# Residual rows of the merged stage: requested from ScalarE's queue at the end of a turn, in place of the sync engine's

## Chip, cores and metric

The kernel runs on one core of a Trainium2 chip. The metric is the device time of one execution in microseconds (us), as the median of several runs. Compute engines are TensorE (PE), VectorE (DVE), ScalarE (ACT) and GpSimd (POOL); the sync engine (SP) only waits and requests DMA transfers. ScalarE can request transfers too. The requests of SP and those of ScalarE go through two separate queues onto the same 16 DMA engines.

## The reference

Two blocks are added to x (8 batches of 512 tokens, 1024 features), each behind a gate:

```python
x = x + tanh(g_xattn[0]) * mlstm(layernorm(x), ctx, ctx, Wi, bi, Wf, bf, ln_scale)
x = x + tanh(g_ffn[0]) * ffn(layernorm(x), router_w, gate_w, up_w, down_w, shared_gate_w, shared_up_w, shared_down_w)
```

`mlstm` has 16 heads of 64. Its gates are computed from q, k and v together; the decay matrix D comes from cumulated log-sigmoids and a running maximum; then C = (q k^T / 8) * D is divided by max(|row sum|, exp(-max)), multiplied by v, and normalized per head. `ffn` is a mixture of 16 experts of width 512, top 2, with renormalized weights, plus a shared expert of width 1024. All is float32.

## The kernel before

The 4096 tokens are cut into 32 chunks of 128 rows, 4 chunks to a batch. `mix_block` is the merged stage: in it the mLSTM, the router and half of the shared expert are computed chunk by chunk. `ffn_block` follows; there the routed experts and the other half of the shared expert are computed tile by tile, and the results are joined. The change touches `mix_block` alone.

The order inside `mix_block` is written out by hand. `TURN` is a list of steps such as "A4" or "R1" (a letter for the stage, a digit for the part), and `OFFSET` says for which chunk each letter works in a turn, counted from the turn's own. Every engine walks through the same list and executes those steps for which it has a function; so the position of a step sets only its place among the steps of the same engine. Engines meet through semaphores. One turn is made for each chunk: four for the first batch, a loop over the batches 1 to 6 with four turns in its body, and seven turns at the end, the last three of which only finish old chunks.

What matters around the change, by engine:

- SP, in the order of a turn before: D1 (L330, copies a chunk of x into spare rows of `mid_y`, DRAM to DRAM), A4 (L366 the decay rows out to `mid_s_row`, L369 and L375 the gate row out and back as the broadcast `gbd`, in two halves), E2 (L392, normalized rows out to `mid_xn`), F1 (L385, broadcast load of `qs_t` in two halves; not for the first chunk of a batch), J1 (L397, the finished rows of chunk c-2 out to `mid_z`), R1 (L337, the residual rows of chunk c into the same slot of `x1`), X1 (L326, the input rows of a chunk four further on). L337 first waits for `z_out`, that is until the write of L397 has landed, since `x1` has two slots. X1 waits for `q_rdy`, which VectorE's L673 gives.
- ScalarE: T1 (L536, load of `ctx_t`) and A1 (L559, load of `ctx_v`) are requested from its queue. Later in the turn come F2 (L542, exponential on `qs_t`), A9 (L579, sixteen exponentials on `gbd`), E3 (L606), Q2 (L531, copy of the transposed queries out of `p_tr`), C1 (L600, square), Q3 (L531 again). The next turn begins with U1 (L612, tanh on `p_g`), H1 (L618) and A3 (L562).
- VectorE: E1 (L794) adds the residual rows in `x1` to the mixer's output, early in the turn after R1.
- TensorE: L898 makes the transposes of four kinds into one PSUM tile `p_tr`, so that a transpose waits until the copy before it has been taken out. The last step of a turn is Q3.

In the profile, `x` and `x1` both appear as `x` (numbers are left out of names), so `x<-in_x` is L326 or L337. A turn takes about 37 us.

Of the kernel before, what the change touches and what calls it, by code (L numbers as in the profile page):

```python
# [11 lines left out]
P = 128  # L12
B, S, D = 8, 512, 1024
T = B * S
# [4 lines left out]
CPB = S // P  # L19
# [9 lines left out]
PIECES = 12  # L29
# [6 lines left out]
def ge(eng, sem, n):  # L36

    if isinstance(n, int) and n <= 0:
        return
    eng.wait_ge(sem, n)  # L40
# [32 lines left out]
def mix_block(nc, t, keep):  # L73
# [3 lines left out]
    with ExitStack() as ctx:  # L77
        def sb(name, shape, dt=f32):
            return ctx.enter_context(nc.sbuf_tensor(name, shape, dt))
# [4 lines left out]
        def sem(name):  # L84
            return ctx.enter_context(nc.semaphore(name))
# [30 lines left out]
        x1 = sb("x1", [P, 2, D])  # L116
# [47 lines left out]
        x1_in = [sem(f"x1_in{n}") for n in range(2)]  # L164
        z_out = [sem(f"z_out{n}") for n in range(2)]
# [3 lines left out]
        w_hi_rdy, w_split = sem("w_hi_rdy"), sem("w_split")  # L169
# [24 lines left out]
        x_rows = t["x"].rearrange("(c p) d -> c p d", p=P)  # L194
# [12 lines left out]

        TURN = ("U1", "K7", "K8", "A2", "D1", "H1", "B0", "A3", "P1", "E1", "Y1", "A4", "E2", "A1", "B1", "Y2", "B2",
                "Y3", "W1", "F1", "A5", "T1", "J1", "Y4", "N1", "B3", "A6", "L1", "W2", "A7", "N2", "G1", "W3", "W4",
                "R1", "F2", "A9", "A8", "S1", "B4", "Q1", "E3", "G2", "Q2", "G3", "G4", "G5", "G6", "C1", "F3", "C2",  # L210
                "W5", "X1", "E4", "Q3", "W6")
        OFFSET = {"X": 3, "L": 2, "Q": 2, "T": 2, "A": 1, "S": 1, "F": 1, "B": 0, "W": 0, "C": -1, "R": -1,
                  "D": -2, "E": -2, "N": -2, "G": -2, "P": 0, "K": -3, "U": -3, "H": -3, "Y": -3, "J": -3}
        AHEAD = (("T", 1, 0), ("L", 1, 0), ("Q", 1, 0), ("Q", 2, 0), ("Q", 3, 0), ("X", 1, 1), ("A", 1, 0),
# [3 lines left out]
        def schedule(eng, chain, stages, fori):  # L218

            def turn(b, j):  # L220
                for stage, part in TURN:
                    at = j + OFFSET[stage]
                    where = (b + at // CPB, at % CPB) if at // CPB else (b, at)
                    if isinstance(where[0], int) and not 0 <= where[0] < B:
                        continue
                    if stage in stages:
                        stages[stage](int(part), *where)

            for stage, part, j in AHEAD:
                if stage in stages:  # L230
                    stages[stage](part, 0, j)
            for j in range(CPB):
                turn(0, j)
            before = chain.n if chain else 0
            with fori(1, B - 1) as b:
                if chain:
                    chain.base = (b - 1) * chain.per
                for j in range(CPB):
                    turn(b, j)
                if chain:  # L240
                    assert chain.n - before == chain.per, (chain.n - before, chain.per)
            if chain:
                chain.base = (B - 3) * chain.per
            for j in range(CPB + 3):
                turn(B - 1, j)
# [76 lines left out]
        def _(sp):  # L322
# [6 lines left out]
                c = b * CPB + j  # L329
                sp.dma_start(y_spare[c], x_rows[c]).then_inc(fill_in, 16)  # L330

            def stage_r(part, b, j):
                c = b * CPB + j
                ge(sp, z_out[j % 2], 16 * (2 * b + j // 2))
                if isinstance(c, int) and c < 2:
                    sp.wait_ge(w_split, PIECES - 1 + c)
                sp.dma_start(x1[:, j % 2, :], x_rows[c]).then_inc(x1_in[j % 2], 16)  # L337

            def piece_in(p):
                slot, done = w_slot[wp_slot(p)], wp_in[wp_slot(p)]  # L340
                ge(sp, w_split, wp_last(p) + 1)
                if p < GUP:
                    rows = slice(p * P, (p + 1) * P)
                    sp.dma_start(slot[:, 0:FE], t["sg"][rows, 0:FE]).then_inc(done, 16)
                    sp.dma_start(slot[:, FE:D], t["su"][rows, 0:FE]).then_inc(done, 16)
                else:
                    rows = slice((p - GUP) * P, (p - GUP + 1) * P)
                    sp.dma_start(slot, t["sd"][rows, :]).then_inc(done, 16)
# [68 lines left out]
            def stage_p(part, b, j):  # L417
                if turn_is_first(b, j):
                    load_scales()

            schedule(sp, None, {"P": stage_p, "X": stage_x, "R": stage_r, "W": stage_w, "A": stage_a, "D": stage_d,
                                "F": stage_f, "E": stage_e, "J": stage_j}, sp.Fori)

            for n in range(2):
# [81 lines left out]
        def _(act):  # L506
# [17 lines left out]
            def stage_q(part, b, j):  # L524
                c = b * CPB + j
                if part > 1:
# [3 lines left out]
                    act.wait_ge(q_ps, 2 * c + n + 1)  # L530
                    nc.scalar.activation(q_t[:, j % 2, 4 * n:4 * n + 4, :], p_tr[:, :, :], ACT.Copy).then_inc(q_sb, 1)  # L531

            def stage_t(part, b, j):
                c = b * CPB + j
                ge(act, sc_ps, NG * (c - 1))
                nc.scalar.dma_start(ctx_t[:, j % 2], t["ctx_t"][c]).then_inc(ct_in[j % 2], 16)  # L536
# [77 lines left out]
            def stage_h(part, b, j):  # L614
# [2 lines left out]
                ge(act, y_ps, 2 * c)  # L617
                nc.scalar.activation(ht[:, 0, :, :], p_tr[:, :, :], ACT.Copy).then_inc(hh_sb, 1)  # L618

            schedule(act, None, {"T": stage_t, "P": stage_p, "W": stage_w, "Q": stage_q, "F": stage_f, "N": stage_n, "A": stage_a, "B": stage_b, "C": stage_c, "E": stage_e,  # L620
                                 "U": stage_u, "H": stage_h}, act.Fori)

        @block.vector
# [906 lines left out]
def build(nc, t):  # L1530
    f32 = mybir.dt.float32
    with ExitStack() as ctx:

        shapes = {"ident": [P, P], "iota_e": [P, NE], "hot_acc": [P, NE], "tgf": [P, 1],
                  "eidx": [P, 2 * NCH], "rank": [P, 2 * NCH], "wts": [P, 2 * NCH]}
        t["s_row"] = nc.dram_tensor("mid_s_row", (NH, P), f32, kind="Internal").ap()
        keep = {n: ctx.enter_context(nc.sbuf_tensor(n, s, f32)) for n, s in shapes.items()}
        mix_block(nc, t, keep)
        ffn_block(nc, t, keep)
# [44 lines left out]
```

## Time and profile before

| what | value |
| --- | --- |
| median of 3 runs | 3195.69 us (3191.82 to 3200.87) |
| profiled execution | 3198.88 us |
| span of that execution, first to last instruction | 3197.3 us |
| TensorE busy | 2980.9 us, 93% |
| VectorE busy | 1645.7 us, 51% |
| ScalarE busy | 1013.3 us, 32% |
| GpSimd busy | 583.4 us, 18% |
| mean granted TensorE clock | 0.969 |

Busy times are of the whole span. The merged stage takes roughly the first 1300 us, and a share over the whole span hides it; so the rows below are cut to its steady part or to single turns. A wait is the idle time of an engine in front of an instruction, with the instruction that released it. A landing time runs from the issue of a request to its completion.

### The profile page before, as it was taken

Reading aid. Unit: us, or ns where it says so; the run is one execution under the profiler, and the core shown is the slowest. Engines: PE = TensorE matmul, PEld = TensorE weight load, DVE = VectorE, ACT = ScalarE, POOL = GpSimd, SP = SyncE. Lnnn points to the kernel's source line nnn. Section 1 sums busy time; section 2 is a strip of 40 time slices with the busy share of each in tenths; the row PEclk is TensorE's granted clock in tenths of the full one; section 3 lists DMA queues with packets and bytes.
Section 4 is the critical chain, followed back from the end, with each engine's and each line's share of the span. In section 5 each row is a group of like instructions: output and inputs, shape, how many; then the busy total and the mean of one; then the engine's idle time right before and its main releaser. Section 6 shows DMA issues by size and latency. Waiting matters only on the chain.

```text
span 3197.3 us, 50406 instructions
## 1 busy us (share of the span) xinstructions
PE 2980.9 (93%) x17262; PEld 2458.6 (77%) x17263; DVE 1645.7 (51%) x3107; ACT 1013.3 (32%) x1916; POOL 583.4 (18%) x572
## 2 busy tenths in 40 slices
PE   4799899999888998699999999999999999999999
PEld 3677777777777776588888888888888888888887
DVE  4777777777777774333333333333333334444444
ACT  4434334433443431233333333333333331111111
POOL 1333333233233332100000000000000001111111
PEclk8799999999999999899999999999999999999999
DMA  6444444444444441533324433333333224444444
GB/s 194 150 142 146 133 127 139 134 140 152 134 145 133 130 127 48 204 135 138 128 96 171 153 141 135 138 138 137 128 142 124 97 108 164 138 157 138 157 139 150
DMA packets 205736, 441.93 MB, mean 138 GB/s; under 512 B 86784, under 2 KB 87680, under 8 KB 205056
## 3 DMA queue, kind: packets, MB, share of 16 engines
q1 hardware_dynamic: 110544, 333.62, 30.2%
q0 software_dynamic: 24400, 72.96, 6.9%
q10 hardware_dynamic: 70656, 33.56, 4.1%
q8 instruction: 82, 1.34, 0.2%
q14 instruction: 54, 0.44, 0.1%
HBM read 350.72 MB, written 107.18 MB: 143 GB/s over the span
## 4 chain that ended last, share of the span: by engine, by line
PE 57%; DVE 1%; ACT 1%; DMA 1%; issue 0%; ACTq 0%; SPq 0%; DVEq 0%; POOLq 0%
PE p_g_b L1510 18%; PE p_up_b L1510 18%; PE p_y_b L1498 16%; PE p_x_b L1478 3%; PE p_h_b L1485 1%; DVE w_lo_b L1348 1%; ACT w_hi_b L1291 1%; DMA xg_b<-mid_xn,idx_b 0%; ACTq L1149 0%; DMA xg_b<-mid_xn 0%; DMA idx_b<-mid_lists 0%; ACT w_hi_b L1298 0%; ACTq L1134 0%; DVE sg_b L1376 0%; DVE r_b L1404 0%
## 5 line engine op out<-in xcount | busy, mean ns | idle before, releaser
L1510 PE MATMUL p_g_b<-w_hi_b,xt_hi_b 128*128 128x512 f32 x840 | 339.6, 404 | 18.9 <-DVE w_lo_b L1348 17.0
L1364 DVE TENSOR_TENSOR ht_lo_b<-p_h_b,ht_hi_b 128x512 fp32r<-128x512 f32 x105 | 72.6, 691 | 541.4 <-ACT ht_hi_b L1303 541.4
L1498 PE MATMUL p_y_b<-w_hi_b,ht_hi_b 128*128 128x512 f32 x840 | 336.8, 401 | 1.9 <-DVE ht_lo_b L1364 1.9
L1510 PE MATMUL p_up_b<-w_lo_b,xt_hi_b 128*128 128x512 f32 x840 | 329.1, 392 | 0.0
L1510 PE MATMUL p_g_b<-w_hi_b,xt_lo_b 128*128 128x512 f32 x840 | 328.8, 391 | 0.0
L1510 PE MATMUL p_up_b<-w_hi_b,xt_lo_b 128*128 128x512 f32 x840 | 328.6, 391 | 0.0
L1510 PE MATMUL p_up_b<-w_hi_b,xt_hi_b 128*128 128x512 f32 x840 | 328.2, 391 | 0.0
L1498 PE MATMUL p_y_b<-w_hi_b,ht_lo_b 128*128 128x512 f32 x840 | 328.1, 391 | 0.0
L1498 PE MATMUL p_y_b<-w_lo_b,ht_hi_b 128*128 128x512 f32 x840 | 327.7, 390 | 0.0
L1510 PE MATMUL p_g_b<-w_lo_b,xt_hi_b 128*128 128x512 f32 x840 | 327.1, 389 | 0.0
L1376 DVE SCALAR_TENSOR_TENSOR sg_b<-th_b,p_g_b 128x512 f32<-128x512 f32 x105 | 72.2, 688 | 490.9 <-ACT th_b L1333 490.9
L1348 DVE TENSOR_TENSOR w_lo_b<-stage_b,w_hi_b 128x1024 fp32r<-128x1024 f32 x204 | 234.7, 1221 | 108.8 <-ACT w_hi_b L1298 66.9
L1303 ACT ACTIVATE ht_hi_b<-p_h_b 128x512 fp32r<-128x512 f32 x105 | 62.9, 599 | 565.0 <-PE p_h_b L1485 349.8
L961 PE MATMUL p_g<-w_hi,xt 128*128 128x512 f32 x512 | 225.0, 439 | 4.1 <-issue 4.1
L1333 ACT ACTIVATE th_b<-p_g_b 128x512 f32<-128x512 f32 x105 | 63.3, 603 | 517.2 <-PE p_up_b L1510 517.2
L1241 POOL DMA_INDIRECT xg_b<-mid_xn,idx_b x73 | 72.1, 987 | 833.3 <-PE p_x_b L1478 808.6
L961 PE MATMUL p_up<-w_hi,xt 128*128 128x512 f32 x512 | 213.7, 417 | 0.0
L1510 PEld LDWEIGHTS p_g_b<-w_hi_b,xt_hi_b 128*128 128x128 f32 x840 | 158.3, 188 | 54.3 <-DVE w_lo_b L1348 19.0
L1510 PEld LDWEIGHTS p_g_b<-w_lo_b,xt_hi_b 128*128 128x128 f32 x840 | 158.0, 188 | 34.4
L1510 PEld LDWEIGHTS p_g_b<-w_hi_b,xt_lo_b 128*128 128x128 f32 x840 | 158.1, 188 | 34.3
L1510 PEld LDWEIGHTS p_up_b<-w_lo_b,xt_hi_b 128*128 128x128 f32 x840 | 157.9, 188 | 34.3
L1510 PEld LDWEIGHTS p_up_b<-w_hi_b,xt_lo_b 128*128 128x128 f32 x840 | 157.9, 188 | 34.0
(222 smaller groups left out, 5713.0 us busy)
## 6 DMA issues: line engine op xcount, KB each, us to landing
mid_y<-y_b SPq DMA_DIRECT2D x73, 512.0 KB, 3.2
x<-in_x SPq DMA_DIRECT2D x64, 512.0 KB, 3.8
gbd<-mid_g_row SPq DMA_DIRECT2D x64, 512.0 KB, 5.6
stage_b<-in_eg SPq DMA_DIRECT2D x16, 2048.0 KB
stage_b<-in_eu SPq DMA_DIRECT2D x16, 2048.0 KB, 15.2
stage_b<-in_ed SPq DMA_DIRECT2D x16, 2048.0 KB, 19.3
mid_y<-in_x SPq DMA_DIRECT2D x34, 512.0 KB, 5.5
ctx_t<-in_ctx_t ACTq DMA_DIRECT2D x32, 512.0 KB, 3.5
```

Source lines behind the costliest of these rows:

```text
L961: last = nc.tensor.matmul(out[:, :], xt[:, a, k, :], w[:, k, o:o + FE], start=(k == 0 and m == 0), stop=(k == KD - 1 and m == 2))
L1241: nc.gpsimd.indirect_dma_start(out=xg[:, :], out_offset=None, in_=t["xn"], in_offset=bass.IndirectOffsetOnAxis(ap=idx[:, :], axis=0)).then ...
L1291: nc.scalar.activation(w_hi[:, p, :], stage[:, p, :], ACT.Copy).then_inc(gu_hi, 1)
L1303: nc.scalar.activation(ht_hi[:, :, :], p_h[:, :, :], ACT.Copy).then_inc(ht_hi_rdy, 1)
L1333: nc.scalar.activation(th[:, :], p_g[:, :], ACT.Tanh, scale=0.5).then_inc(tanh_rdy, 1)
L1348: nc.vector.tensor_tensor(w_lo[:, p, :], stage[:, p, :], w_hi[:, p, :].bitcast(f32), ALU.subtract).then_inc(sem_lo, 1)
L1364: nc.vector.tensor_tensor(ht_lo[:, :, :], p_h[:, :, :], ht_hi[:, :, :].bitcast(f32), ALU.subtract).then_inc(ht_rdy, 1)
L1376: nc.vector.scalar_tensor_tensor(out=sg[:, :], in0=th[:, :], scalar=1.0, in1=p_g[:, :], op0=ALU.add, op1=ALU.mult).then_inc(silu_step, 1)
L1478: last = nc.tensor.transpose(p_x[k // 4][:, k % 4, :], xg[:, k * P:(k + 1) * P], ident[:, :])
L1485: last = nc.tensor.transpose(p_h[:, k, :], h[:, k * P:(k + 1) * P], ident[:, :])
L1498: last = nc.tensor.matmul(p_y[n][:, :], a[:, k, :], b[:, GUP + k, w], start=(k == 0 and m == 0), stop=(k == FE // P - 1 and m == 2))
L1510: mm = nc.tensor.matmul(out[:, :], a[:, k, :], w[:, k, o:o + FE], start=(k == 0 and m == 0), stop=(k == KD - 1 and m == 2))
```

## The change

Step R1 moves in two ways. In `TURN` it goes from the place between W4 and F2 to the very end of the list. And its function moves from SP to ScalarE: the same wait on `z_out`, the same wait on `w_split` for the first two chunks, the same transfer of 512 KB, requested from ScalarE's queue. SP's order in a turn is then D1, A4, E2, F1, J1, X1. ScalarE's ends with Q3, R1.

```diff
                 "Y3", "W1", "F1", "A5", "T1", "J1", "Y4", "N1", "B3", "A6", "L1", "W2", "A7", "N2", "G1", "W3", "W4",
-                "R1", "F2", "A9", "A8", "S1", "B4", "Q1", "E3", "G2", "Q2", "G3", "G4", "G5", "G6", "C1", "F3", "C2",
-                "W5", "X1", "E4", "Q3", "W6")
+                "F2", "A9", "A8", "S1", "B4", "Q1", "E3", "G2", "Q2", "G3", "G4", "G5", "G6", "C1", "F3", "C2",
+                "W5", "X1", "E4", "Q3", "W6", "R1")
...
-            def stage_r(part, b, j):
-                c = b * CPB + j
-                ge(sp, z_out[j % 2], 16 * (2 * b + j // 2))
-                if isinstance(c, int) and c < 2:
-                    sp.wait_ge(w_split, PIECES - 1 + c)
-                sp.dma_start(x1[:, j % 2, :], x_rows[c]).then_inc(x1_in[j % 2], 16)
...
+            def stage_r(part, b, j):
+                c = b * CPB + j
+                ge(act, z_out[j % 2], 16 * (2 * b + j // 2))
+                if isinstance(c, int) and c < 2:
+                    act.wait_ge(w_split, PIECES - 1 + c)
+                nc.scalar.dma_start(x1[:, j % 2, :], x_rows[c]).then_inc(x1_in[j % 2], 16)
```

"R" is taken out of the list of stages that SP's `schedule` gets, and put into ScalarE's.

## Rows read from the trace of the kernel before

**Rows 1.** Busy time by stretch: length, PE, PEld, DVE, ACT, POOL, PEclk, DMA, GB/s

```profile
130.00:1160.00 1030.00, 935.72 (x7282) 766.21 (x7281) 779.80 (x1852) 413.19 (x975) 339.90 (x242) 0.96 0.44 136
```

**Rows 2.** Waits of PE, 160 to 1160 us: total us, times, longest

```profile
PE p_tr L898 <- ACT q_t L531: 47.9, 20, 4.1
```

**Rows 3.** Waits of ACT, same stretch

```profile
ACT qs_t L542 <- DMA qs_t<-mid_s_row: 152.2, 20, 9.4
...
ACT th L612 <- PE p_up L961: 85.9, 27, 6.0
```

**Rows 4.** Timeline of one turn: start us, us, engine, line [idle before <-releaser]

```profile
719.06 0.81 DVE L673 TENSOR_SCALAR q<-x,mv,rs 128x1024 f32<-128x1024 f32 x1
...
725.05 1.06 ACT L542 ACTIVATE qs_t<-qs_t 128x1024 f32<-128x1024 f32 x1 [8.22 <-DMA qs_t<-mid_s_row]
...
731.42 0.66 PE L898 MATMUL p_tr<-ident,q 128*128 128x128 f32 x4 [2.98 <-ACT q_t L531]
...
736.45 0.60 ACT L612 ACTIVATE th<-p_g 128x512 f32<-128x512 f32 x1 [3.66 <-PE p_up L961]
...
743.12 1.20 DVE L794 TENSOR_TENSOR x<-x,sq 128x1024 f32<-128x1024 f32 x1
```

**Rows 5.** Waits of SP's queue, 160 to 1160 us

```profile
SPq L366 <- DVE rows L709: 430.1, 21, 22.5
SPq L337 <- DMA mid_z<-x: 196.6, 27, 8.3
```

**Rows 6.** Timeline of SP in the same turn

```profile
718.15 0.68 SPq L397 DMA_DIRECT2D mid_z<-x  x1
726.16 0.36 SPq L337 DMA_DIRECT2D x<-in_x  x1
726.78 0.35 SPq L326 DMA_DIRECT2D x<-in_x  x1
```

**Rows 7.** Waits of DVE, 160 to 1160 us, the largest of seventeen

```profile
DVE var L777 <- ACT sq L600: 70.2, 27, 4.4
```

**Rows 8.** Busy time by stretch within that turn, columns as in rows 1

```profile
720.00:724.00 4.00, 4.00 (x24) 3.38 (x24) 2.89 (x14) 0.00 (x0) 2.18 (x2) 1.00 1.04 354
...
732.00:737.00 5.00, 5.00 (x37) 3.75 (x39) 2.58 (x11) 1.34 (x3) 2.96 (x2) 0.66 0.02 5
```

**Rows 9.** Landing of the two `gbd` loads (L375), turn at 750, then turn at 715

```profile
DMA to landing us min/median/max: 3.8/5.7/7.6
...
DMA to landing us min/median/max: 4.9/5.3/5.7
```

**Rows 10.** Landings: L385 (`qs_t`), L337, L397 in the stage; L397 from 1180 on

```profile
DMA to landing us min/median/max: 5.7/7.3/8.5
...
DMA to landing us min/median/max: 3.3/3.7/3.8
...
DMA to landing us min/median/max: 6.5/8.0/8.9
...
DMA to landing us min/median/max: 2.6/2.6/2.6
```

**Rows 11.** ScalarE's load of `ctx_t`: ns of issue min/median/max, and landing

```profile
L536 ACTq DMA_DIRECT2D ctx_t<-in_ctx_t x26: 345/351/374, 185.2 to 1122.8; - x26
...
DMA to landing us min/median/max: 3.1/3.4/9.1
```

**Rows 12.** Timeline, the turn with the shortest idle time before L612

```profile
1142.20 0.60 ACT L531 ACTIVATE q_t<-p_tr 128x512 f32<-128x512 f32 x1
1144.91 0.60 ACT L612 ACTIVATE th<-p_g 128x512 f32<-128x512 f32 x1 [2.11 <-PE p_up L961]
...
1151.76 1.21 DVE L794 TENSOR_TENSOR x<-x,sq 128x1024 f32<-128x1024 f32 x1
```

**Rows 13.** Timeline, the first residual load and its use

```profile
100.76 0.33 SPq L337 DMA_DIRECT2D x<-in_x  x1
...
107.33 1.20 DVE L794 TENSOR_TENSOR x<-x,sq 128x1024 f32<-128x1024 f32 x1
```

More of the change, by code:

```diff
@@ L419, in stage_p @@
                     load_scales()
-            schedule(sp, None, {"P": stage_p, "X": stage_x, "R": stage_r, "W": stage_w, "A": stage_a, "D": stage_d,
+            schedule(sp, None, {"P": stage_p, "X": stage_x, "W": stage_w, "A": stage_a, "D": stage_d,
                                 "F": stage_f, "E": stage_e, "J": stage_j}, sp.Fori)
@@ L618, in stage_h @@
                 nc.scalar.activation(ht[:, 0, :, :], p_tr[:, :, :], ACT.Copy).then_inc(hh_sb, 1)
-            schedule(act, None, {"T": stage_t, "P": stage_p, "W": stage_w, "Q": stage_q, "F": stage_f, "N": stage_n, "A": stage_a, "B": stage_b, "C": stage_c, "E": stage_e,
+            schedule(act, None, {"R": stage_r, "T": stage_t, "P": stage_p, "W": stage_w, "Q": stage_q, "F": stage_f, "N": stage_n, "A": stage_a, "B": stage_b, "C": stage_c, "E": stage_e,
                                  "U": stage_u, "H": stage_h}, act.Fori)
```

## The prediction, made before the changed kernel ran

> **What bounds the kernel now.** I read the busy time by stage first, then who waits for whom on each engine inside the merged stage, then one turn in order of time. The table by stage says where the change can act: the steady part of the merged stage, 130 to 1160 us, holds 935.7 us of TensorE work in 1030 us [rows 1]. TensorE is the bound, and its waits there are short: the largest is 47.9 us in 20 waits of the transposes (L898) for ScalarE's copy of the transposed queries (L531) [rows 2]. Where that hole comes from stands in ScalarE's own waits: L542, the exponential on `qs_t`, stands 152.2 us in 20 waits, 7.6 each, for the broadcast load of `qs_t` [rows 3]. One turn of some 37 us shows the chain [rows 4]: L542 starts at 725.05 after 8.22 us idle, the sixteen exponentials of L579 and the copy L531 stand behind it, and TensorE's next transposes start at 731.42 after 2.98 us idle, released by L531. What makes `qs_t` land later costs TensorE that much in each such turn. What ends elsewhere costs nothing until it reaches TensorE.
>
> **What the change removes from SP.** SP stands 196.6 us in 27 waits at L337, 7.3 us a turn, until the write of the finished rows (L397) has landed; then it requests the residual rows [rows 5]. In the turn shown the write is issued at 718.15, the residual load at 726.16, and behind it the load of the next input rows at 726.78 (L326) and, 0.6 us later, the copy into the spare rows (L330) [rows 6]. After that SP has nothing to do until the next turn: its largest wait is 430.1 us in 21 waits at L366 for VectorE's `rows` [rows 5], some 20 us each. The 7.3 us taken away become longer waiting there. The broadcast loads of `gbd` and `qs_t` (L375, L385) are issued ahead of the place where SP was held, so they don't move. And nobody waits for the two requests that are set free: VectorE, which reads the input rows, has seventeen rows of waits in the stage, none of them for a DMA; the largest is L777 for ScalarE [rows 7]. Gain from SP: 0.
>
> **What starts earlier, and beside which traffic.** L326 needs the previous input rows to be used up. VectorE's L673 does that from 719.06 to 719.87 [rows 4], so L326 can go out near 720 and L330 0.6 us behind it, some 6.5 us earlier than now. That is the one thing that the change lets loose near the critical chain, since `qs_t` lands only at 725.05. The DMA engines are full then: share 1.04 from 720 to 724 [rows 8]. Two bounds for what the freed 1 MB does to `qs_t`. If one queue takes its requests in the order of issue, 0: `qs_t` and the write are ahead on the same SP queue. If they share, the nearest row is the turn at 750, where ScalarE's `ctx_t` load of 512 KB goes out in the middle of the `gbd` pair: the later half of `gbd` lands after 7.6 us, against 5.7 us in the turn at 715 [rows 9], so 1.9 us for the neighbour. That row is of two different queues. Within one queue the rows speak for order. The residual load takes 3.3 to 3.8 us in all 27 turns although 1 MB follows it 0.6 and 1.2 us later. And in the last turns, with no `gbd` and `qs_t` ahead, the write takes 2.6 us in place of 6.5 to 8.9 [rows 10]: its 8 us are the backlog ahead of it. I take 0, by the rows of one queue, and keep 1.9 us a turn as the other end.
>
> The Trainium skill (DMA: Bandwidth & Descriptors, Queues, rings and completion order) says that the descriptors of one ring are consumed in ring order, while a DMA engine takes turns between queue rows. By the first half the freed requests cost `qs_t` nothing; by the second a load moved to ScalarE's row no longer stands behind SP's traffic but shares with it. The trace agrees as far as the 3.8 us and the 7.6 us above go.
>
> **What is added to ScalarE.** Each of 32 turns gets one wait and one request, behind the second copy L531. The price is that of `ctx_t` on the same queue, 345 to 374 ns for the same 512 KB [rows 11]; with the register steps for address and wait value I estimate 0.5 us, and take twice the 374 ns, 0.75 us, as the upper bound. Does the wait hold? The write had landed by 726.16 [rows 6], and the copy ends at 732.8 (L612's start less its idle time, 736.45 - 3.66 [rows 4]): no, with 6 us to spare. Queued behind it on ScalarE is L612, the tanh of the next turn. It waits for TensorE's `p_up` in all 27 turns, 85.9 us together, 3.2 us each [rows 3], and 2.11 us where the gap is tightest, in the turn at 1142 [rows 12]. 0.75 fits into 2.11. Cost 0; without that cover it would be 0.75 us in 27 turns, 20 us.
>
> **When the residual rows are there.** They are requested at the turn's end now and used by L794 in the next turn. In the turn shown: copy done at 732.8, request out near 733.4, landing 3.3 to 3.8 us later as now [rows 10], so 737, and L794 starts at 743.12 [rows 4]. In the tight turn the copy ends at 1142.80 and L794 starts at 1151.76 [rows 12]: 8.96 us, less 0.6 and 3.8, leaves 4.5. The DMA engines are idle by then, share 0.02 from 732 to 737 [rows 8]. The ends are the fastest and the slowest landing of `ctx_t`, 3.1 and 9.1 us [rows 11]; the slow one, which is beside `gbd`, would be 0.7 us late. I take the quiet one: 0. In the first turn that has residual rows the load waits for a weight piece in the same slot: it is issued at 100.76 and used at 107.33 [rows 13], stays where it is, and ScalarE has nothing else to do then. The last three turns have no L531; the request follows the square L600, L612 waits there too, and I bound them at 3 x 0.75 us and take 0.
>
> **Sum.** Against the profiled execution's own 3198.9 us (span 3197.3): SP 0, freed requests 0, ScalarE 0, residual load 0. That execution is 3.2 us above the median of the three runs, which lie 9 us apart. The forecast is that median, 3196 us. Scatter: behind the 2.98 us hole the granted clock falls, mean 0.66 from 732 to 737 [rows 8], which is the 1.2 GHz level for 3.4 of 5 us and costs 1.7 us of TensorE work. A few such stretches falling elsewhere move the total by about 5 us; with half the spread of the runs on top this case's own range is 3185 to 3207.
>
> **The rivals.**
> - Slower, the freed requests press on `qs_t`. If they share, it lands 1.9 us later. It decides at once, without a threshold, since ScalarE waits for it in 20 turns and TensorE behind ScalarE in 20: 20 x 1.9 is 38 us, and up to 20 more half-clock stretches of 1.7 us make it 72. Time 3234 to 3268, most likely 3240. For it: the share of 1.04. Against it: one queue, and its landings above. Chance 0.08.
> - Slower, ScalarE's queue itself: a request that costs more than 2.1 us holds L612, or a landing above 8.4 us holds L794. At 0.75 us in 27 turns it gives 3216. Against it, both covers. Chance 0.04.
> - Faster, by traffic that I misjudge: SP is never held, and the residual load leaves the middle of the turn. If that took 0.7 us of the 2.4 us hole (47.9 / 20) in 20 turns, 14 us, and two half-clock stretches, it would be 3179. No wait in the rows names such a path. Chance 0.06.
> - The change doesn't do what it says, because the write hasn't landed at the turn's end and ScalarE stands there in SP's place. The write would need 14 us after its issue; it takes 8.9 at most [rows 10]. Chance 0.01, with the second rival's time.
> - No change: 0.81.
>
> About 0.3%, 9.6 us, is what a measurement of this kernel can tell from nothing; a little of the last case's scatter lies beyond it on each side: faster 0.08, same 0.79, slower 0.13. The range leaves out most of the first and third rival and nothing of the last case: 3185 to 3209.
>
> **What the changed profile would show.** Right: no wait of SP for `mid_z`, and L366's wait longer by about as much; the input rows issued 6 us earlier in the turn and landing later than now, behind the backlog; the residual load on ScalarE's queue landing in 3.3 to 3.8 us; L542's wait for `qs_t` still near 7.6 us and TensorE's for L531 near 2.4; L612 still released by `p_up`. Wrong: a median landing of `qs_t` above the present 7.3 us [rows 10], another releaser at L612, or VectorE's L794 waiting for a DMA.

## The result and the profile after

The changed kernel takes 3205.3 us (3191.96 to 3221.46, 20 runs), the kernel before 3194.45 us (3184.78 to 3208.93, 20 runs). The ratio is 1.0033 with a 95% interval of 1.0022 to 1.0044: slower by 10.5 us, 7 to 14. The forecast was 3196 us in a range of 3185 to 3209, with 0.79 on no change beyond 0.3% and 0.13 on slower. The time lies in the range. But the loss is real, and it lies just beyond the 9.6 us up to which the forecast called the outcome the same; by its likeliest case it should have been zero.

The profiled execution of the changed kernel was the fastest of its 20 (3191.96 us, span 3190.4). So its total shows no loss, and the trace has to be read place by place, against several others. The stage table first, columns as in rows 1:

```profile
130.00:1160.00 1030.00, 943.18 (x7367) 774.11 (x7366) 788.88 (x1861) 415.60 (x983) 342.38 (x244) 0.96 0.45 138
```

The waits from 160 to 1160 us, as in rows 2, 3 and 5 (total us, times, longest). The copy that was L531 is L524 now, and L531 is the residual load:

```profile
PE p_tr L898 <- ACT q_t L524: 44.2, 20, 4.3
PE p_tr L898 <- DVE th L858: 35.1, 27, 2.5
...
ACT qs_t L542 <- DMA qs_t<-mid_s_row: 148.5, 20, 9.4
...
ACT th L612 <- PE p_up L961: 81.1, 27, 4.4
...
SPq L359 <- DVE rows L709: 493.6, 21, 25.5
...
SPq L326 <- DVE q L673: 74.0, 26, 5.7
```

SP no longer waits for the write (196.6 us before). 63.5 us of that stand now at `rows`, 493.6 us against 430.1 [rows 5], and 74.0 us at L326, which before had nothing left to wait for. The wait for `qs_t` is 148.5 us against 152.2 [rows 3]; L612 is still released by `p_up`. Landings in the changed kernel: `qs_t`, the residual load on ScalarE's queue, the input rows (L326), the write:

```profile
DMA to landing us min/median/max: 5.7/7.1/9.3
...
DMA to landing us min/median/max: 3.1/3.3/5.2
...
DMA to landing us min/median/max: 3.9/5.5/8.8
...
DMA to landing us min/median/max: 6.7/7.9/9.5
```

`qs_t` and the write are where they were in this trace [rows 10]; the other traces with early input rows say something else of `qs_t`, which stands in the account of the prediction below. The residual load lands after 3.3 us in the median, 3.7 before, with a new maximum of 5.2 us in place of 3.8. The input rows land after 5.5 us in the median, 4.8 before. The wait that has grown most on TensorE is the one at L898 for VectorE's gated product L858. The same view of the kernel before, two rows that do not stand ahead of the prediction:

```profile
PE p_tr L898 <- DVE th L858: 29.5, 26, 1.2
...
PE p_tr L898 <- issue: 1.1, 1, 1.1
```

The second row is the same wait in the one turn that is left (at 213.14), where the view names no releaser. So 35.1 us stand against 30.6: 4.5 us more in total, and a longest wait of 2.5 us in place of 1.2. In time order, VectorE in the turn at 319 of the changed kernel, then in the same turn (at 323) of the kernel before:

```profile
317.62 0.21 DVE L842 TENSOR_SCALAR wts<-ew,wts 128x1 f32 x1
320.90 0.69 DVE L855 SCALAR_TENSOR_TENSOR th<-th,p_g 128x512 f32<-128x512 f32 x1 [3.06 <-issue]
```

```profile
319.93 0.21 DVE L842 TENSOR_SCALAR wts<-ew,wts 128x1 f32 x1
323.47 0.69 DVE L855 SCALAR_TENSOR_TENSOR th<-th,p_g 128x512 f32<-128x512 f32 x1 [3.33 <-ACT th L612]
```

In both VectorE is done early and then stands for 3 us. Before, the tanh L612 of ScalarE ends that. In the changed kernel L612 starts at 318.97 and ends at 319.57, and VectorE starts only at 320.90, with nothing that the profile knows as a reason: "issue". ScalarE's side of that turn, with the residual load in front:

```profile
315.19 0.60 ACT L524 ACTIVATE q_t<-p_tr 128x512 f32<-128x512 f32 x1 [0.41 <-PE p_tr L898]
315.33 0.34 ACTq L531 DMA_DIRECT2D x<-in_x  x1
318.97 0.60 ACT L612 ACTIVATE th<-p_g 128x512 f32<-128x512 f32 x1 [3.19 <-PE p_up L961]
```

What the DMA engines carry then is in the queue rows of the DMA view. First the changed kernel from 316.2 to 318.6, then its 318.6 to 319.4; then the kernel before, 318.6 to 321.2 and 321.2 to 322.0 (packets, MB, share of 16 engines):

```profile
q10 hardware_dynamic: 136, 0.50, 65.5%
q8 instruction: 1, 0.02, 5.0%
```

```profile
q10 hardware_dynamic: 3, 0.01, 5.3%
q14 instruction: 1, 0.01, 2.5%
```

```profile
q8 instruction: 1, 0.02, 3.0%
```

```profile
q14 instruction: 1, 0.01, 2.4%
```

q8 and q14 carry instructions. A turn is a quarter of the loop's body, and this turn is the first behind the jump back: the program has to be fetched anew. Before, the 16 KB packet of q8 has the DMA engines to itself and takes 1.2 us (3.0% of 16 engines in 2.6 us); the 8 KB packet of q14 starts 1.5 us before L612. In the changed kernel the residual load's 128 packets (q10) run at the same moment, the q8 packet takes 1.9 us (5.0% of 16 in 2.4 us), and the q14 packet starts only with L612.

No row says which engine a packet of q14 is for. But over the five turns behind a jump the distances fit VectorE. In the changed kernel that packet starts 0.02 us after L612 and 0.63, 0.35, 0.48 and 0.78 us before it, and VectorE starts 1.85 to 1.92 us after the packet in all five. In the kernel before it starts 1.3 to 1.5 us before L612 (3.4 in the last of the five), early enough for VectorE to start when the tanh has ended. So I read the hole as VectorE waiting for its next instructions. The profile calls only this one wait "issue"; in the four others it names ScalarE's tanh as before, and they show only when the start of L855 is compared with the end of L612. The Trainium skill (Runtime: NRT & Kernel Launch, Instruction fetch mechanics) says that a taken branch out of the resident window forces a DMA fetch of the target before execution goes on; the trace agrees, with VectorE 1.3 us late here. It shows besides that the packet of such a fetch takes longer beside the kernel's own load.

From here on I measure this by one distance: start of L612 to start of the transposes L898 of `th`. It is 2.09 to 2.11 us in 26 of the 27 turns from 160 to 1160 us of the kernel before, and the sum of its differences from 2.10 us over the 27 turns is called the excess. It is 0.1 us before and 4.8 us in the changed kernel, of which 4.0 lie in the five turns behind a jump back (1.30, 0.65, 0.87, 0.74, 0.49).

The longer hole has an echo in the granted clock. TensorE around that turn, changed kernel and kernel before:

```profile
322.37 0.66 PE L898 MATMUL p_tr<-ident,th 128*128 128x128 f32 x4 [2.50 <-DVE th L858]
```

```profile
324.93 0.66 PE L898 MATMUL p_tr<-ident,th 128*128 128x128 f32 x4 [1.20 <-DVE th L858]
```

And the clock (the third number from the end) in the 3.4 us that begin some 4.5 us after L612, again changed kernel, then before:

```profile
323.60:327.00 3.40, 3.40 (x18) 2.35 (x15) 3.19 (x7) 0.72 (x3) 2.35 (x1) 0.51 0.04 5
```

```profile
327.20:330.60 3.40, 3.40 (x26) 2.64 (x26) 3.31 (x6) 1.65 (x3) 1.54 (x1) 1.00 0.03 7
```

TensorE stood 2.50 us in place of 1.20, and then ran 3.4 us at the 1.2 GHz level, which costs 1.7 us. Three of the five turns behind a jump have such a stretch within 5 us of L612, none in the kernel before. Excess and echo together are 4.8 + 3 x 1.7 = 9.9 us.

That is a count at one place, and the rest of the stage does not stand still. All stretches of low clock from 130 to 1160 us together last 78.5 us in the trace of the kernel before and 78.5 us in this one (78.5 and 88.7 in the second trace of each, e5 and e1 below), so here the three came in place of others. And TensorE's wait for its own program, 3 us ahead of L612 in the turns behind a jump, has become shorter. The kernel before, then the changed kernel:

```profile
PE p_g L961 <- issue: 4.1, 5, 2.0
```

```profile
PE p_g L961 <- issue: 1.9, 5, 0.7
```

Whether the low clock belongs to the loss is better read from all executions, since each one's mean granted clock is on record. It is 0.9716, 0.9709 and 0.9709 in the three sets of the kernel before that were run beside the experiments (100 executions), and 0.9693, 0.9686 and 0.9680 in the changed kernel and in e1 and e4 below (41 executions). Three more stretches of 3.4 us would be 0.0016, and the differences are 0.0016 to 0.0036: the low clock belongs to the loss in these three. In e11 it is 0.9707, no lower than before, though that kernel loses 13 us.

### The profile page after: what moved, and what is told of

The parts are those of the page before. It is cut to its first block, busy times and chain, and to the rows that moved or that the text cites. A ratio compares the mean times of both kernels' runs of the same rounds, so it can differ in the third digit from the quotient of the medians.

```text
span 3190.4 us, 50394 instructions
## 1 busy us (share of the span) xinstructions
PE 2981.4 (93%) x17262; PEld 2461.8 (77%) x17263; DVE 1651.3 (52%) x3107; ACT 1012.6 (32%) x1916; POOL 584.8 (18%) x572
## 4 chain that ended last, share of the span: by engine, by line
PE 57%; DVE 1%; ACT 1%; issue 0%; DMA 0%; ACTq 0%; DVEq 0%; POOLq 0%
PE p_g_b L1510 18%; PE p_up_b L1510 18%; PE p_y_b L1498 16%; PE p_x_b L1478 3%; PE p_h_b L1485 1%; DVE w_lo_b L1348 1%; ACT w_hi_b L1291 1%; DMA xg_b<-mid_xn,idx_b 0%; ACTq L1149 0%; DMA idx_b<-mid_lists 0%; ACTq L1134 0%; DVE r_b L1404 0%; DVE sg_b L1376 0%; DVE r_b L1395 0%; ACT th_b L1333 0%
## 5 line engine op out<-in xcount | busy, mean ns | idle before, releaser
L961 PE MATMUL p_g<-w_hi,xt 128*128 128x512 f32 x512 | 224.2, 438 | 1.9 <-issue 1.9
L961 PE MATMUL p_up<-w_hi,xt 128*128 128x512 f32 x512 | 212.8, 416 | 0.0
```

The source lines that it names most:

```text
L961: last = nc.tensor.matmul(out[:, :], xt[:, a, k, :], w[:, k, o:o + FE], start=(k == 0 and m == 0), stop=(k == KD - 1 and m == 2))
```

## The experiments

Theory A is the first rival of the prediction: the input rows and the spare copy, set free early, press on `qs_t`. Theory B is the second rival: the request on ScalarE's queue itself; after e1 to e4 it took the form B2, instruction fetches that meet the load's packets. All ratios of the experiments are against runs of the kernel before on the same chip. The wait of TensorE for the gated product is the row that a reader can find in each trace; it is given with each run.

**e1_again**: the changed kernel, unaltered.

> The changed kernel unaltered, so that the three edits beside it have a reference on the same chip. If the 20 runs of the result hold, it is 0.2 to 0.45% slower than the kernel before, some 3200 to 3208 us; a ratio of 1.000 would say that the loss belongs to a chip or a session.

Measured: 3201.21 against 3191.61 us, ratio 1.0049 (1.0028 to 1.0070). Wait for the gated product 34.7 us, longest 2.4; excess 4.2 us; three stretches of low clock. The loss is there again, and so are its marks, in a trace of a longer span (3197.8).

**e2_hold**: input rows and spare copy late again, residual load as in the changed kernel.

```diff
+                "Z1", "F2", "A9", "A8", ...
+            def stage_z(part, b, j):
+                ge_apart(sp, past, (z_out[j % 2], 16 * (2 * b + j // 2)))
```

> The changed kernel, but SP still stands at the old place until the write of the finished rows has landed, without requesting anything there; so the input rows and the spare copy go out as late as before, and only the residual load is at the turn's end on ScalarE's queue. Theory A (the loss comes from the freed input rows and spare copy, which press on qs_t, gbd and the write): ratio 1.000, about 3195 us, mean landings of gbd, normalized rows and write back at 5.8, 7.5 and 7.9 us. Theory B (the loss comes from the residual load on ScalarE's queue at the turn's end: request time on ScalarE, or its traffic there): ratio as the changed kernel's, 1.003.

Measured: 3196.99 us, ratio 1.0017 (1.0001 to 1.0032). Between the two theories. Excess 2.5 us, one stretch of low clock. In four of the five turns behind a jump the load goes out 4.2 to 4.5 us before L612 here, and the excess there is 0.2 to 0.4; in the fifth it goes out 3.4 us before, as in the changed kernel (3.2 to 3.6), and there it is 0.67. So part of the loss hangs on how closely the load meets the fetches. Against e1 and e4 on the same chip having the input rows late also takes 7 to 10 us off the loss, by the medians; the account below puts 5 of them down to the excess and the low clock, and the rest stays open.

**e3_sp_end**: the residual load at the turn's end, but on SP, behind the input rows.

```diff
-                "R1", "F2", "A9", "A8", ...
+                "F2", "A9", "A8", ...
-                "W5", "X1", "E4", "Q3", "W6")
+                "W5", "X1", "E4", "Q3", "W6", "R1")
```

> The kernel before, with the residual load still on SP but as the last step of a turn, so behind the input rows: these go out early, the residual load and the spare copy about as late as before. ScalarE's program is untouched. Theory A with the input rows as its cause: as slow as the changed kernel, 1.003. Theory A with the spare copy as its cause, or theory B: 1.000.

Measured: 3195.20 us, ratio 1.0006 (0.9993 to 1.0019). SP comes to the step when the write has landed, long before ScalarE's end of the turn, so the load keeps its time (issued 10.6 us before L612 in the turn at 729, 10.3 in that turn of the kernel before); only the input rows are early. That alone costs at most 6 us and most likely 2. Excess 0.7 us, no stretch.

**e4_hold_copy**: SP's standing between the input rows and the spare copy.

```diff
+                "W5", "X1", "Z1", "E4", "Q3", "W6", "R1")
```

`Z1` is the step of e2.

> The changed kernel, with SP's standing put between the input rows and the spare copy: input rows early, spare copy as late as before, residual load on ScalarE's queue at the turn's end. Theory A by the spare copy: 1.000. Theory A by the input rows, or theory B: 1.003.

Measured: 3203.78 us, ratio 1.0038 (1.0019 to 1.0056), the changed kernel's loss. The spare copy is not the cause. Excess 4.5 us, three stretches.

**e5_null**: the kernel before, unaltered.

> The kernel before, unaltered: a second trace of it, for the scatter between executions. All theories: ratio 1.000; TensorE's transposes of the gated product start 2.10 us after ScalarE's tanh in every turn, 0 to 0.5 us of excess over 27 turns (the changed kernel has 4.8 and 4.2 us in its two traces); mean landing of qs_t about 7.15 us. If these two numbers come out as in the changed kernel, they are scatter and no cause.

Measured: 3193.18 against 3194.53 us, ratio 0.9996 (0.9978 to 1.0014), excess 0.4 us, no stretch. It also shows what is mere scatter: the mean landing of `gbd` was 5.8 us in the first trace of this kernel and 6.5 us in the second, so the 6.4 us of the changed kernel says nothing.

**e6_act_early**: the load on ScalarE's queue right behind the exponentials, ahead of the fetches.

```diff
+                "F2", "A9", "R1", "A8", ...
+                "W5", "X1", "E4", "Q3", "W6", "R2")
+                if (isinstance(c, int) and c < 2) != (part == 2):
+                    return
```

> The changed kernel, with the residual load requested from ScalarE's queue some 3 us earlier, right behind the sixteen exponentials (only the first two chunks stay at the end of the turn, for their wait). Theory B2 (the loss is instruction fetches that queue behind the residual load's packets at the turn where the loop closes): excess over 2.10 us falls from 4.5 to under 1.5 us, and the ratio from 1.004 to what the freed requests alone cost, 1.000 to 1.001. Theory A (freed requests): ratio stays at 1.003 to 1.005.

Measured: 3201.98 against 3194.53 us, ratio 1.0027 (1.0010 to 1.0044). The excess falls as B2 says, to 1.2 us without a stretch, but the ratio does not fall with it: B2 had 1.000 to 1.001 for it, and what came is nearer to the 1.003 to 1.005 of theory A. The load also went out some 7 us earlier behind a jump than in the changed kernel (10.4 to 12.0 us before L612), not 3. TensorE's wait for the copy of the queries, 56.7 us in this trace against 47.9 and 49.9 in the two of the kernel before, would carry 7 us. The request itself does not: L606 follows the last exponential as closely as before. But e3, whose input rows alone are early, has 60.5 us in that wait and no loss clear of noise, so the wait is no proof either. This run is the strongest sign that the fetches are not all.

**e7_extra_end**: the kernel before, and one more copy at the turn's end from ScalarE's queue.

```diff
+            def stage_v(part, b, j):
+                c = b * CPB + j
+                nc.scalar.dma_start(t["x1"].rearrange("(c p) d -> c p d", p=P)[c], x_rows[c]).then_inc(extra_in, 16)
```

> The kernel before, with one more 512 KB copy, DRAM to DRAM, requested from ScalarE's queue as the last step of each turn; everything else is where it was, and the copy's result is used by nobody. Theory B2: excess over 2.10 us of 4 us or more in the loop's closing turns, and slower by 5 to 10 us, ratio 1.0015 to 1.003. Theory A: excess 0, ratio 1.000.

Measured: 3195.86 us, ratio 1.0006 (0.9989 to 1.0023). Excess 1.9 us, one stretch: the effect is there at its place and smaller than expected, and the time is not slower clear of noise. Two things differ from the changed kernel. This copy is 16 packets of 32 KB, one for each engine, where the residual load is 128 of 4 KB. And it goes out 4.1 to 5.1 us before L612 behind a jump, where the residual load goes out 3.2 to 3.6 us before; the two turns where it was earliest have no excess. Which of the two makes the effect smaller was not tested. In this run and in e8, e11 and e12 the engine that requests the copies also waits at the end of the stage until they have landed.

**e8_extra_behind**: the kernel before, and one more copy on SP's queue directly behind the write (the same `stage_v` on SP, placed behind J1).

> The kernel before, with one more 512 KB copy, DRAM to DRAM, requested from SP's queue directly behind the write of the finished rows, 0.6 us after it, with nobody using the result. It doubles what stands behind qs_t in the same queue, and earlier than the changed kernel does. Theory A (what stands behind presses on qs_t): mean landing of qs_t above 7.8 us and TensorE's wait for L531 above 60 us, ratio 1.005 or more. One queue in order: landing of qs_t 7.1 to 7.5, ratio 1.000 to 1.001, the residual load's request unchanged.

Measured: 3190.38 us, ratio 0.9993 (0.9976 to 1.0009). Median landing of `qs_t` 7.2 us, wait for L531's copy 50.1 us. Theory A misses by every number; one queue in order holds.

**e9_act_late**: the load on ScalarE's queue in the next turn, behind L612 and the fetches.

```diff
-        TURN = ("U1", "K7", "K8", ...
+        TURN = ("U1", "R1", "K7", "K8", ...
-                "W5", "X1", "E4", "Q3", "W6", "R1")
+                "W5", "X1", "E4", "Q3", "W6")
-        OFFSET = {... "R": -1,
+        OFFSET = {... "R": -2,
```

> The changed kernel, with the residual load requested from ScalarE's queue one step later, in the next turn behind the tanh L612, so 3 us further on and behind the instruction fetches; SP is as free as in the changed kernel. Theory B2 (instruction fetches of the loop's closing turn queue behind the load): excess over 2.10 us near 0, and a ratio of what the freed requests cost alone, 1.000 to 1.002. If the whole loss were the freed input rows (theory A): 1.004 with the excess gone. If any request on ScalarE's queue costs (not only at this place): 1.003 as well.

Measured: 3201.49 against 3195.03 us, ratio 1.0025 (1.0010 to 1.0040). The ratio is above what B2 had for it. The excess is gone (0.9 us, of which 0.2 behind a jump), and a new cost has come: in the five turns behind a jump the load lands 5.9 to 9.7 us after its request, 3.4 us elsewhere, and L794 has to wait for it. From this trace, VectorE's and TensorE's waits:

```profile
DVE x L794 <- DMA x<-in_x: 6.4, 3, 3.9
...
PE p_small L943 <- DVE rows L709: 7.9, 5, 4.0
```

Before, the second was 0.9 us in one wait (1.5 in two in e5's trace). So some 7 of the 8 us can be this.

**e10_late_hold**: the same, with SP's standing at its old place (the step `Z1` where e2 has it).

> As the run before it, and SP stands at its old place until the write has landed, so that input rows and spare copy go out late as in the kernel before. Both causes taken away: ratio 1.000, excess near 0, wait of TensorE for L531 48 to 52 us. Against the run before it, it gives the price of the freed requests with ScalarE's request held fixed: theory A 5 to 10 us, one queue in order 0 to 2 us.

Measured: 3201.97 us, ratio 1.0022 (1.0010 to 1.0034). Excess 1.0 us, none behind a jump. Its wait in place of L943 is

```profile
PE p_small L946 <- DVE rows L712: 8.6, 5, 3.3
```

which is as large as the loss. For the freed requests the pair is the cleanest comparison: 0.0025 against 0.0022, 1 us apart, but each with 4 to 5 us on either side, so that a price of 5 us is not excluded. My expectation of 1.000 had left out that the load comes too late in those turns.

**e11_rows_end**: the kernel before, and three row-wise copies at the turn's end from ScalarE's queue.

```diff
+            def stage_v(part, b, j):
+                c = b * CPB + j
+                for n in range(3):
+                    nc.scalar.dma_start(t["extra"].rearrange("(n c p) d -> n c p d", n=3, p=P)[n][c][:, 0:1020], x_rows[c][:, 0:1020]).then_inc(extra_in, 16)
```

> The kernel before, with three more row-wise copies (128 rows of 4080 bytes each, DRAM to DRAM, used by nobody) requested from ScalarE's queue as the last step of each turn: three times the packets that the residual load puts at this place. Theory B2: excess over 2.10 us above 8 us, slower by 10 us or more, ratio 1.003 to 1.008. If fetches don't queue behind such packets: excess under 2 us, as in the run with one copy of large packets, and 1.000.

Measured: 3210.48 against 3195.03 us, ratio 1.0042 (1.0028 to 1.0057). SP's program is that of the kernel before, and L612 is still released by `p_up` in all 27 turns; three requests more a turn and their traffic make the loss, 13 us. Excess 6.1 us, under the 8 that I expected, with four stretches of low clock. Some of the loss may lie behind the stage: from the last L794 to the end it is 1953.6 us here, 1950.9 and 1950.4 in the two traces of the kernel before. The trace shows the mechanism at its largest: VectorE's waits without a cause, one of them in order of time, and TensorE's wait:

```profile
DVE th L862 <- issue: 13.4, 4, 5.4
...
779.24 0.69 DVE L862 SCALAR_TENSOR_TENSOR th<-th,p_g 128x512 f32<-128x512 f32 x1 [5.39 <-issue]
...
PE p_tr L905 <- DVE th L865: 36.7, 27, 3.2
```

ScalarE's tanh had ended at 777.23 there, so VectorE starts 2.0 us late.

**e12_rows_behind**: the kernel before, and two row-wise copies on SP's queue behind the write (the same copies, placed behind J1).

> The kernel before, with two such row-wise copies requested from SP's queue directly behind the write of the finished rows, so twice the packets of the freed input rows, and earlier. If row-sized requests behind qs_t in the same queue press on it (theory A in the form that is left): mean landing of qs_t above 7.6 us, TensorE's wait for L531 above 58 us, ratio 1.004 or more. One queue in order: landing 7.1 to 7.3, 48 to 52 us, ratio 1.000 to 1.001.

Measured: 3197.64 us, ratio 1.0011 (1.0001 to 1.0022). Median landing of `qs_t` 7.2 us as before; TensorE's waits in it:

```profile
PE p_tr L905 <- ACT q_t L538: 52.6, 20, 5.0
PE p_tr L905 <- DVE th L865: 30.6, 27, 1.2
```

1 MB of row-sized packets behind `qs_t` costs it nothing that these rows show. The 3.5 us lie elsewhere. One place is TensorE's wait for its own program, 4.1 and 4.9 us in the two traces of the kernel before and here

```profile
PE p_g L968 <- issue: 9.9, 5, 3.3
```

Another may be behind the stage: from the last L794 to the end of the span it is 1954.8 us here and 1950.9 in the kernel before.

The runs side by side. "Loss" is the ratio's, in us of 3194; "wait" is TensorE's for the gated product; "echo" the number of low-clock stretches within 5 us of L612 behind a jump, at 1.7 us each; "other" the new wait of e9 and e10. Excess and echo are from one trace each. "Account" is the sum of these three terms.

| kernel | loss (95%) | wait | excess | echo | other | account |
| --- | --- | --- | --- | --- | --- | --- |
| e5_null | -1.3 (-7 to 4) | 31.0 | 0.4 | 0 | | 0.4 |
| e8_extra_behind | -2.2 (-8 to 3) | 30.9 | 0.3 | 0 | | 0.3 |
| e12_rows_behind | 3.5 (0 to 7) | 30.6 | 0.5 | 0 | | 0.5 |
| e3_sp_end | 1.9 (-2 to 6) | 31.3 | 0.7 | 0 | | 0.7 |
| e7_extra_end | 1.9 (-4 to 7) | 32.3 | 1.9 | 1 | | 3.6 |
| e2_hold | 5.4 (0 to 10) | 33.0 | 2.5 | 1 | | 4.2 |
| e6_act_early | 8.6 (3 to 14) | 31.9 | 1.2 | 0 | | 1.2 |
| e9_act_late | 8.0 (3 to 13) | 31.3 | 0.9 | 0 | 7.0 | 7.9 |
| e10_late_hold | 7.0 (3 to 11) | 30.8 | 1.0 | 0 | 7.7 | 8.7 |
| changed kernel | 10.5 (7 to 14) | 35.1 | 4.8 | 3 | | 9.9 |
| e4_hold_copy | 12.1 (6 to 18) | 35.0 | 4.5 | 3 | | 9.6 |
| e1_again | 15.7 (9 to 22) | 34.7 | 4.2 | 3 | | 9.3 |
| e11_rows_end | 13.4 (9 to 18) | 36.7 | 6.1 | 4 | | 12.9 |

Twelve of the thirteen accounts lie inside the interval of the loss beside them, e1_again's at its lower edge; e6_act_early's falls 7 us short of its loss. This is weaker support than it looks. The intervals are 7 to 14 us wide, and the account picks three terms where others move as much. TensorE's wait for its own program (L961) is 1.6 to 3.1 us in the six traces with early input rows, 4.1 to 5.9 in five others and 7.1 to 9.9 in e7, e10 and e12. The low-clock stretches of the stage together last 48 to 92 us, and up to half of that is lost. And from one L612 to the one 28 turns on TensorE stands 95.3 and 92.3 us in the two traces of the kernel before, 87.7 in the changed kernel's, whose execution was a fast one. So it is shown that the load at this place holds VectorE up at the fetches and that this takes 4 to 5 us from TensorE; that some 5 us more come by the clock is borne out by the executions of three kernels; that the two are the whole of the 10.5 us is argued, and e6 speaks against it.

## Why the prediction was right, and where it was not

- **TensorE is the bound, and SP's standing is worth nothing.** Right. But SP's 196.6 us did not all become a longer wait for `rows`, as forecast: 63.5 us did, and 74.0 us stand at L326 for `q`, a wait that the prediction left out. That e8 and e12 leave the landing of `qs_t` at 7.2 us fits the order within SP's queue, as rows 10 were read.
- **Freed requests: 0 taken, 1.9 us a turn as the other end.** The choice was right to within a few microseconds. e3 gives 1.9 us in all (-2 to 6), and e9 against e10 gives 1. Whether it is exactly zero stays open. The prediction named a median landing of `qs_t` above 7.3 us as a sign of being wrong, and it is there: 7.4, 7.4, 7.5 and 7.6 us in e1, e3, e4 and e9, with 7.1 and 7.3 in the changed kernel and e6, against 7.2 or 7.3 in seven of the eight traces with late input rows (7.5 in e11). And TensorE's wait for the copy of the queries is 54.8 to 60.5 us in five of the six traces with early input rows (the changed kernel's own 44.2 is the sixth) and 47.9 to 52.6 in the eight others. That would be a price of some 5 us, and e6 needs it. The times of e3, and of e9 against e10, neither show nor exclude 5 us, and one trace of each kernel doesn't decide it. It was not tried to put the input rows early with nothing else changed in more runs.
- **The request on ScalarE: 0.** Right. L612 is released by `p_up` in all 27 turns, as before.
- **When the residual rows are there: 0.** For L794 this was right: landing 3.1 to 5.2 us (3.3 to 3.8 forecast), and no wait of L794 for a DMA in the changed kernel. But this is the step that failed. The prediction called the DMA engines idle at the turn's end, from one turn's share of 0.02 [rows 8], and asked only whether the load would be in time. It did not ask who else uses the engines in those 4 us. Instruction packets run there, and once in four turns, behind the loop's jump, VectorE is waiting for one: it stood up to 1.3 us longer. The term was 0 and measured 4 to 5 us; the low clock behind it, counted at that place, is 5 us more. Rows for it could be had before. The page of the kernel before has one in its queue section (packets, MB, share of 16 engines), an average over the span, which hides that its packets sit in a place where somebody waits. The DMA view of the very stretch whose share of 0.02 is quoted, 732 to 737, has two, in a turn where nobody waited for them. The page, then that view:

```profile
q8 instruction: 82, 1.34, 0.2%
```

```profile
q8 instruction: 1, 0.02, 1.1%
q14 instruction: 1, 0.01, 0.6%
```

- **Rivals.** The second rival, ScalarE's queue itself, had the right culprit and direction at 3216 us and 0.04, but not the mechanism: neither L612 nor L794 is held. The first rival had 0.08 and is refuted in its size, 38 us and more; a few microseconds of it stay possible, as said. The half-clock stretches were taken as scatter of both signs; behind L612 they come with one sign, because the hole ahead of them is always lengthened.
- **Range.** The 3205.3 us lie inside, and even inside the last case's own 3185 to 3207, but that is luck: this width was scatter around no change, and the 20 runs show a loss clear of noise. (What lifted 3207 to 3209 the prediction does not say.) The 0.79 for "same" was too much: it rested on a sum in which each term was zero by its cover, and none of those covers was checked at the turn that differs from the others.

## What to carry to other kernels

A transfer that is moved into an "idle" stretch of the DMA engines should be checked against the instruction queues in that stretch, above all in the first turn behind a loop's jump: an engine that starts late, with an instruction packet just ahead of it, may be waiting for its program. "issue" as its releaser is a hint, but here the profile gave it in only one of five such turns of the changed kernel, so compare the start with the end of what it is said to wait for. Read the turn that closes the loop apart from the others; a term near zero in 22 turns can be 0.8 us in the other five. And a small hole in front of TensorE is not priced by its length alone: look whether the granted clock falls behind it.

## What the runs showed of the hardware that I had not expected

- Behind the five jumps an instruction packet of 16 KB took 0.9 to 1.2 us in the kernel before and 1.3 to 1.9 us beside a load of 512 KB in 4 KB packets; VectorE started 0.5 to 1.3 us late in the changed kernel, and up to 2.0 us with three such copies. A copy in 16 packets of 32 KB, of the same size but requested up to 2 us earlier, did less: excess 1.9 against 4.2 to 4.8 us.
- It works the other way too: a load requested right behind the fetches landed after 5.9 to 9.7 us in those turns, 3.4 us in the median (e9).
- Three of the five lengthened holes in each of the changed kernel, e1 and e4, and four of five in e11, were followed within 5 us of L612 by 3.4 us at the 1.2 GHz level; one in e2 and one in e7. The same holes at their normal length, 1.2 us, never were in any of the 14 traces. Not every long hole was: of the changed kernel's five the third, with an excess of 0.87 us, was not, and the fourth, with 0.74 us, was.
- Traffic put into the same queue behind the two loads of `qs_t` and the write of the finished rows, 0.6 us after the write, left the median landing of `qs_t` at 7.2 us (e8 with 0.5 MB, e12 with 1 MB).
